# Loads laid out by partition with the masks first, tables ahead of the later one-hot rows, and weight centring and folding moved within VectorE's front

### What is the reference?

```python
# token stage
mask = adj_mat & ~eye
weighted = where(mask, rel_dist, 0)
neighbor_feats = einsum('bij,bjd->bid', weighted, neighbor_embed[ids]) * w_rd
h = concat([atom_embed[ids], neighbor_feats]) @ w1 + b1
h = silu(layernorm(h) * gamma + beta) @ w2 + b2
# attention stage, on x = layernorm(h)
content, values, key_ph = x @ mc_w + mc_b, x @ ve_w + ve_b, tanh(x @ cpe_w + cpe_b) * PI
ctx = cumsum(x @ kce_w + kce_b) / pos
st_ph = tanh(gelu(concat([x, ctx]) @ ksk_w1 + ksk_b1) @ ksk_w2 + ksk_b2) * PI
...                       # phase products summed over the tokens before
h = h + x + (layernorm(combined) * ln_g + ln_b) @ out_w + out_b
# experts
h = h + sum over the best 2 of 8 experts of gelu(xn @ W1[e] + b1[e]) @ W2[e] + b2[e]
```

### Which lines change?

Distances and masks are laid out in memory by partition, so that a partition's part of a batch is one run of 8 KB (distances) or, for a pair's two masks, 4 KB; before, it was four runs of 2 KB and of 512 B. A pair's masks are loaded by one transfer ahead of both its distances, with a semaphore of their own. The first block of constants shrinks from 391 KB to about 167 KB, with a 4 x 4 `pick` in place of a corner of the identity; the rest moves to the `folded` block. TensorE runs seven spin products ahead of the spreading and not the eight before the value products, and makes the tables between the second and the third spread product; VectorE makes one-hot rows 0 and 1, the tables' copy, then rows 2 and 3. Centring of w2, b2 and the value weights goes behind the constants, the folded biases behind pair 0's `h`. In `ORDER` pair 0's first norm comes ahead of both maskings of pair 1.

```diff
--- before.py
+++ after.py
@@ -67,9 +67,9 @@
 
 
 EARLY = [("atom_T1", D + 1, ATOMS), ("neigh_T", D, ATOMS), ("w1a_b1", D + 1, D), ("w1b", D, D),
-         ("w_rd", D, 1), ("part_id", P, 1), ("gamma", P, 1), ("beta", P, 1), ("w2_bd", P, P),
-         ("b2_rows", P, D), ("ident", P, P), ("tri", P, P), ("half_ones", P, NH_)]
-FOLD = [("pp_tok", P, NC * PH), ("deltas", P, W), ("kce_T_bd", P, P), ("ksk1c_bd", P, P), ("ksk1c_dup", D, P),
+         ("w_rd", D, 1), ("part_id", P, 1), ("pick", B, B)]
+FOLD = [("ident", P, P), ("gamma", P, 1), ("beta", P, 1), ("w2_bd", P, P), ("b2_rows", P, D), ("tri", P, P),
+        ("half_ones", P, NH_), ("pp_tok", P, NC * PH), ("deltas", P, W), ("kce_T_bd", P, P), ("ksk1c_bd", P, P), ("ksk1c_dup", D, P),
         ("kce_b", D, 1), ("ksk_b1", P, 1), ("vk_bd", P, VK), ("vk_b", P, VK), ("ln_g", P, 1), ("out_bd", P, P),
         ("ln_b", D, P), ("out_w", D, D), ("out_b", P, D)]
 LATE = [("pp_T", PH, L), ("hop1x_bd", P, P), ("hop1p", PH, P), ("hop_b1", P, 1), ("ksk1x_bd", P, P),
@@ -80,7 +80,7 @@
        ("tie", P, E)]
 
 
-ORDER = ("T0 T0 T0 T1 T0 T1 T0 T0 T1 T0 T1 P0 P0 T1 P0 T1 Q0 P0 T1 W0 P0 Q0 P1 Q0 Q0 P1 Q0 Q0 Q0 Q0 P1 C0 P1 "
+ORDER = ("T0 T0 T0 T0 T1 T1 T0 T0 T1 T0 T1 P0 P0 T1 P0 T1 Q0 P0 T1 W0 P0 Q0 P1 Q0 Q0 P1 Q0 Q0 Q0 Q0 P1 C0 P1 "
          "P1 C0 Q1 C0 Q1 C0 C0 Q1 C0 C0 Q1 C0 C0 X0 Q1 X0 Q1 X0 C1 Q1 X0 X0 Q1 C1 X0 C1 X0 C1 X0 C1 X0 C1 X0 "
          "C1 X0 C1 X0 C1 X0 X0 X1 X0 X0 X1 X0 X0 X0 X1 X0 X0 X0 X1 X0 X0 X1 X1 X1 X1 X1 X0 X1 X1 X1 X1 X1 X1 "
          "X1 X1 X1 X1 X1 X1 X1 X1 X1 X1").split()
@@ -246,6 +246,7 @@
 
         early_in, ids_in, fold_in, late_in, ffn_in = [sem(n + "_in") for n in ("early", "ids", "fold", "late", "ffn")]
         dist_in = [sem(f"dist_in{b}") for b in range(B)]
+        masks_in = [sem(f"masks_in{g}") for g in range(NG)]
         stored = sem("stored")
 
         dve_step, pool_step = sem("dve_step"), sem("pool_step")
@@ -295,15 +296,15 @@
             sp.dma_start(ids_sb, ids).then_inc(ids_in, 16)
             sp.dma_start(early_sb[:, :], early).then_inc(early_in, 16)
 
-            def load(b):
-                sp.dma_start(mask_in[:, b], mask[b].rearrange("(c p) j -> p c j", p=P)).then_inc(dist_in[b], 16)
-                sp.dma_start(dist_sb[:, b], dist[b].rearrange("(c p) j -> p c j", p=P)).then_inc(dist_in[b], 16)
-
-            load(0)
-            load(1)
+            def load_pair(g):
+                at = slice(2 * g * (NC * L // 4), (2 * g + 2) * (NC * L // 4))
+                sp.dma_start(mask_in[:, 2 * g:2 * g + 2], mask[:, at].rearrange("p (b c l) -> p b c l", b=2, c=NC)).then_inc(masks_in[g], 16)
+                for b in (2 * g, 2 * g + 1):
+                    sp.dma_start(dist_sb[:, b], dist[b].rearrange("p (c j) -> p c j", c=NC)).then_inc(dist_in[b], 16)
+
+            load_pair(0)
             sp.dma_start(fold_sb[:, :], folded).then_inc(fold_in, 16)
-            load(2)
-            load(3)
+            load_pair(1)
             sp.dma_start(late_sb[:, :], late).then_inc(late_in, 16)
             sp.dma_start(ffn_sb[:, :], ffn).then_inc(ffn_in, 16)
             sp.wait_ge(S["dist_masked"], 2 * B)
@@ -320,8 +321,8 @@
         def _(pool):
             nc.gpsimd.iota(invpos[:, :], [[1, L]], base=1, channel_multiplier=0,
                            allow_small_or_imprecise_dtypes=True).then_inc(S["pos_set"], 1)
+            nc.gpsimd.memset(spin[:, :], 0.5).then_inc(S["spin_set"], 1)
             nc.gpsimd.memset(ones[:, :], 1.0).then_inc(S["ones_set"], 1)
-            nc.gpsimd.memset(spin[:, :], 0.5).then_inc(S["spin_set"], 1)
             nc.gpsimd.memset(half_pi[:, :], PI / 2).then_inc(S["ones_set"], 1)
             nc.gpsimd.memset(sq[:, :, D:D + 1], EPS).then_inc(S["ones_set"], 1)
             one = xhl[:, :, 2 * D:2 * D + MASK_ROWS].bitcast(F32)
@@ -335,7 +336,7 @@
                 for f in range(NH_):
 
                     b = 2 * g + f
-                    pool.wait_ge(dist_in[b], 32)
+                    pool.wait_ge(masks_in[g], 16)
                     for c in range(NC):
                         diag = mask_sb[:, b, c, c * P:(c + 1) * P].bitcast(I8)
                         nc.gpsimd.affine_select(out=diag, in_=diag, compare_op=ALU.not_equal, fill=0.0, base=0,
@@ -580,18 +581,26 @@
 
             def token(g):
                 if g == 0:
-                    pe.wait_ge(S["ids_set"], 2)
-                    for n in range(B):
+                    def spread(n):
                         nc.tensor.matmul(bank[n][0:ATOMS, :], pick_bf[:, n * ATOMS:(n + 1) * ATOMS], ids_bf[:, :],
                                          start=True, stop=True).then_inc(S["spread_mm"], 1)
+
+                    pe.wait_ge(S["spin_set"], 1)
+                    spin_products(7, 7)
+                    pe.wait_ge(S["ids_set"], 2)
+                    spread(0)
+                    spread(1)
                     pe.wait_ge(S["w1_centred"], 2)
                     nc.tensor.matmul(bank[6][0:ATOMS, 0:D], K["atom_T1"], w1ac[:, :], start=True, stop=True)
                     nc.tensor.matmul(bank[6][0:ATOMS, D:2 * D], K["neigh_T"], w1bc[:, :], start=True,
                                      stop=True).then_inc(S["tables_mm"], 1)
+                    spread(2)
+                    spread(3)
                     pe.wait_ge(S["tables_set"], 1)
+                    pe.wait_ge(S["onehot_set"], 2)
+                if g:
+                    yield
                     pe.wait_ge(S["onehot_set"], 4)
-                if g:
-                    yield
                 for t in range(8):
                     at = (8 * g + t) * P
                     mm = nc.tensor.matmul(b3(5 if g == 0 else 7)[:, t], onehot[:, at:at + P], tables[:, D:2 * D],
@@ -632,7 +641,6 @@
                 mm.then_inc(S["h1t_mm"], 1)
                 yield
                 if g == 0:
-                    pe.wait_ge(S["spin_set"], 1)
                     spin_products(6, 2)
                 pe.wait_ge(S["h1_norm"], g + 1)
                 pe.wait_ge(S["h_mean_set"], g) if g else pe.wait_ge(S["neigh_set"], 2)
@@ -677,9 +685,6 @@
                     pe.wait_ge(S["center_set"], 2 * g)
                 nc.tensor.matmul(bank[2][0:2 * SGH, :], K["sg1_bd"], x_t[:, :], start=True,
                                  stop=True).then_inc(S["sg_mm"], 1)
-                if g == 0:
-                    pe.wait_ge(S["h_set"], 1)
-                    spin_products(8, 5)
                 pe.wait_ge(S["fold_set"], 1)
 
                 def joint(c, i):
@@ -987,7 +992,7 @@
                 dve.wait_ge(ids_in, 16)
                 nc.vector.tensor_copy(ids_bf[:, :], ids_sb).then_inc(S["ids_set"], 1)
                 dve.wait_ge(early_in, 16)
-                nc.vector.tensor_copy(pick_bf.rearrange("k (b a) -> k b a", b=B), bc_rows(K["ident"][0:B, 0:B], ATOMS)).then_inc(S["ids_set"], 1)
+                nc.vector.tensor_copy(pick_bf.rearrange("k (b a) -> k b a", b=B), bc_rows(K["pick"], ATOMS)).then_inc(S["ids_set"], 1)
 
                 nc.vector.tensor_reduce(w_mean[:, 0:1], K["w1a_b1"], AX_X, ALU.add)
                 link(nc.vector.tensor_reduce(w_mean[0:D, 1:2], K["w1b"], AX_X, ALU.add))
@@ -996,6 +1001,19 @@
                 nc.vector.tensor_scalar(w1ac[:, :], K["w1a_b1"], w_mean[:, 0:1], None, ALU.add).then_inc(S["w1_centred"], 1)
                 nc.vector.tensor_scalar(w1bc[:, :], K["w1b"], w_mean[0:D, 1:2], K["w_rd"], ALU.add,
                                         ALU.mult).then_inc(S["w1_centred"], 1)
+                def onehot_rows(n):
+                    dve.wait_ge(S["spread_mm"], n + 1)
+                    nc.vector.tensor_scalar(onehot[:, n * 512:(n + 1) * 512], bank[n][0:ATOMS, :],
+                                            K["part_id"][0:ATOMS, :], None, ALU.is_equal).then_inc(S["onehot_set"], 1)
+
+                onehot_rows(0)
+                onehot_rows(1)
+                dve.wait_ge(S["tables_mm"], 1)
+                nc.vector.tensor_copy(tables[:, :], bank[6][0:ATOMS, 0:2 * D]).then_inc(S["tables_set"], 1)
+                onehot_rows(2)
+                onehot_rows(3)
+
+            def centred_token_weights():
                 halves = K["w2_bd"].rearrange("p (b d) -> p b d", d=D)
                 link(nc.vector.tensor_reduce(w2_mean[:, :], halves, AX_X, ALU.add))
                 link(nc.vector.tensor_scalar(w2_mean[:, :], w2_mean[:, :], 1.0 / D, None, ALU.mult))
@@ -1005,15 +1023,9 @@
                 link(nc.vector.tensor_scalar(shift[:, 0:1], shift[:, 0:1], 1.0 / D, None, ALU.mult))
                 nc.vector.tensor_scalar(b2c_rows[:, :], K["b2_rows"], shift[:, 0:1], None,
                                         ALU.subtract).then_inc(S["w2_centred"], 1)
-                for n in range(4):
-                    dve.wait_ge(S["spread_mm"], n + 1)
-                    nc.vector.tensor_scalar(onehot[:, n * 512:(n + 1) * 512], bank[n][0:ATOMS, :],
-                                            K["part_id"][0:ATOMS, :], None, ALU.is_equal).then_inc(S["onehot_set"], 1)
```

(32 more changed lines are left out.)

### What does the profiler show before the change?

One profiled execution on the slowest core, in us unless ns is written; L12 is line 12 of the kernel. 1 busy time (PEld: TensorE's weight loads), 2 busy tenths in 40 slices (PEclk: granted clock), 3 DMA queues, 4 the chain that ended last, 5 costly groups with the idle time before them and its releaser, 6 DMA issues.

```text
span 178.2 us, 2298 instructions
## 1 busy us (share of the span) xinstructions
PE 148.4 (83%) x782; PEld 89.1 (50%) x782; DVE 121.8 (68%) x348; ACT 76.2 (43%) x126; POOL 15.4 (9%) x41
## 2 busy tenths in 40 slices
PE   0659999998990595798895999978999999789991
PEld 0355565525790212746774935636657454443430
DVE  6977796589788898999898998993324485031011
ACT  2001153374476532873962013726322745635540
POOL 4022220316100440000000000000000000000000
PEclk9999999999997556659998559999999999999999
DMA  5899953000000000000000000000000000002011
GB/s 147 277 393 361 390 233 89 34 0 0 0 4 0 0 0 0 0 4 0 0 4 0 0 0 0 6 0 0 0 4 0 0 0 0 0 4 59 0 29 29
DMA packets 7138, 9.20 MB, mean 52 GB/s; under 512 B 2388, under 2 KB 4436, under 8 KB 7128
## 3 DMA queue, kind: packets, MB, share of 16 engines
q1 hardware_dynamic: 7128, 9.07, 15.1%
HBM read 8.55 MB, written 0.52 MB: 51 GB/s over the span
## 4 chain that ended last, share of the span: by engine, by line
PE 57%; DVE 33%; issue 4%; ACT 4%; POOL 0%; DVEq 0%; ACTq 0%; POOLq 0%
PE bank L925 9%; PE bank L909 5%; PE bank L619 5%; PE bank L571 4%; PE bank L910 4%; PE bank L597 3%; DVE q_sc L1208 3%; DVE invpos L986 2%; PE bank L774 2%; PE bank L610 2%; PE bank L831 2%; PE bank L825 2%; DVE q_sc L1215 2%; DVE onehot L1010 1%; PE bank L686 1%
## 5 line engine op out<-in xcount | busy, mean ns | idle before, releaser
L558 ACT ACTIVATE hid<-bank 128x512 f32<-128x512 f32 x32 | 17.9, 599 | 21.4 <-PE bank L910 21.3
L571 PE MATMUL bank<-spin 128*128 128x512 bf16 x68 | 18.8, 422 | 0.4 <-DVE score L1320 0.4
L925 PE MATMUL bank<-hid,ffn_sb 128*64 128x512 f32 x64 | 16.8, 614 | 0.0
L1335 DVE TENSOR_TENSOR h<-bank,h 128x256 f32<-128x256 f32 x4 | 1.7, 422 | 21.7 <-PE bank L936 21.7
L909 PE MATMUL bank<-xp,w1hi 128*128 128x512 f32 x32 | 14.7, 458 | 0.4 <-ACT xp L542 0.4
L910 PE MATMUL bank<-xp,w1lo 128*128 128x512 f32 x32 | 12.6, 395 | 0.0
L571 PEld LDWEIGHTS bank<-spin 128*128 128x128 bf16 x68 | 7.1, 112 | 10.1 <-issue 4.9
L1020 DVE TENSOR_TENSOR dist_sb<-dist_sb,mask_in 128x1024 f32<-128x1024 f32 x8 | 9.4, 1221 | 3.2 <-POOL mask_in L341 3.2
L1233 DVE TENSOR_TENSOR dist_sb<-bank,early_sb 128x256 f32<-128x256 f32 x16 | 6.0, 420 | 7.8 <-PE bank L779 6.9
L909 PEld LDWEIGHTS bank<-xp,w1hi 128*128 128x128 f32 x32 | 6.0, 188 | 8.6 <-ACT hid L558 4.4
L619 PE MATMUL bank<-dist_sb,neigh 128*64 128x512 f32 x32 | 8.6, 660 | 0.0
(11 more groups left out here) (266 smaller groups left out, 336.3 us busy)
## 6 DMA issues: line engine op xcount, KB each, us to landing
dist_sb<-in_dist SPq DMA_DIRECT2D x4, 1024.0 KB, 11.0
mask_in<-in_mask SPq DMA_DIRECT2D x4, 256.0 KB, 10.2
ffn_sb<-in_ffn SPq DMA_DIRECT2D x1, 816.0 KB, 10.9
fold_sb<-in_folded SPq DMA_DIRECT2D x1, 772.0 KB, 12.5
late_sb<-in_late SPq DMA_DIRECT2D x1, 728.5 KB, 11.5
mask_in<-in_mrows SPq DMA_DIRECT2D x1, 512.0 KB, 4.2
out<-h SPq DMA_DIRECT2D x8, 64.0 KB, 1.7
early_sb<-in_early SPq DMA_DIRECT2D x1, 391.0 KB, 3.1
```

Of the source, the lines that this page charges most:

```text
L558: nc.scalar.activation(hid[:, at % HB], bank[hid_bank[at % 3]][:, :], ACT.Gelu).then_inc(S["hid_set"], 1)
L571: nc.tensor.matmul(bank[i][:, :], spin[:, 0:P], spin[:, :], start=True, stop=True)
L925: mm = nc.tensor.matmul(bank[2][j * D:(j + 1) * D, :], K["e_w2"][:, (e + j) * D:(e + j + 1) * D], hid[:, (at + j) % HB], start=False, stop ...
```

### How long did it take before?

| what | before |
|---|---|
| median of 3 runs | 179.95 us (179.75 to 180.32) |
| the profiled execution's own time | 179.91 us |
| its span in the profile | 178.2 us |
| PE busy | 148.4 us (83%) |
| VectorE (DVE) busy | 121.8 us (68%) |
| ScalarE (ACT) busy | 76.2 us (43%) |
| GpSimd (POOL) busy | 15.4 us (9%) |
| mean granted TensorE clock | 0.914 |

### Faster or slower?

Run time went down by 2.7%.

The changed kernel takes 175.08 us (median of 4, 174.86 to 176.16); beside it the kernel before took 180.13 us. The ratio is 0.973, with a 95% interval of 0.9695 to 0.9765: 5.05 us less. The profiled execution took 175.03 us, with a span of 173.3 us.

What follows compares the result with a forecast made beforehand. The prediction took VectorE to bound the front. The scan starts 1.5 + 0.88 + 1.57 + 1.0 - 1.3 = 3.65 us sooner, so 179.95 - 3.65 = 176.3 us, range 174.3 to 178.7 us.

Steps and rivals of the forecast that it cites:

- what bounds the front is VectorE: Front of the kernel: VectorE masks pair 0 until 17.88 us, then is busy with short waits up to the scan at 41.88 us.
- The tables give little, since the distances set when masking starts: Ahead of the one-hot rows: moving the 1.3 us centring of w2 and b2 away gives little by itself.
- Pair 0 masked 1.5 us sooner: Pair 0's masking on VectorE: done at about 16.4 us, from 1.18 us of waiting removed and 0.3 us for fewer early bytes.
- The wait of 1.18 us for the diagonals: VectorE's second masking batch of pair 0: with masks loaded first, its 1.18 us wait for GpSimd's diagonals goes.
- The folding leaves the path and fills waits: Ahead of the scan: 3.4 us of folding moves earlier, filling waits of 0.88, 1.57 and, in shorter ones, 1.0 us.
- the first term: First number in the sum for the scan's earlier start: pair 0 masked 1.5 us sooner.
- these eight go: TensorE before L686: its eight spin products go, as it no longer waits there for the folding; no size given.
- The rival of a low clock: Clock at 0.50 in 58 to 66 us stays low some 8 us longer, costing 4 us and more: 181.0 us; slower 0.07.
- The seven spin products give a faster first pair: TensorE ahead of the spreading: seven spin products should give it a faster first pair; no size given.

### Why was the prediction right, and where its steps were wrong?

The time was forecast as 3.65 us shorter, and it came out 5.05 us shorter (180.13 to 175.08 us), within the range. The direction and about three quarters of the size were right. But the time was reached in part by luck: the prediction began from "what bounds the front is VectorE", and the chain of waits shows TensorE's line there, from 10.90 to 35.12 us of the kernel before. One step was wrong, and two terms were badly sized.

**Main cause.** The work that sets the end of the front is a line of TensorE's products, which now begins sooner, because the tables are ready sooner, and has no folding and no eight spin products at its end. In the kernel before, TensorE started its neighbour rows at 10.90 us, when the tables were copied; the chain of waits ran through it to 35.12 us and then through ScalarE's squares and VectorE's norm and folding, and TensorE started its value products at 42.02 us, when VectorE had folded the biases. In the changed kernel these starts are 8.34 and 37.06 us: 2.56 and 4.96 us sooner. 4.96 us is the gain of the kernel within 0.1 us, which is closer than such a start tells in general: in four kernels with a part undone the profiled time grew by 0.4 to 0.5 us less than the start moved. Two parts make up the 4.96 us. With folding and spin products both back in their old places, and the new order of tables, centring and one-hot rows and the new loads kept, the value products start at 39.20 us: so these bring 42.02 - 39.20 = 2.82 us, and taking the folding and the eight spin products out of the way brings 39.20 - 37.06 = 2.14 us. The medians say the same: that kernel took 176.98 us, 1.9 us above the changed one. Within the first part, the new order and the new loads don't add: undone one at a time they cost 3.1 and 1.4 us, together more than 2.82, and undoing both was not tried. Nor was the new place of pair 0's first norm ever undone.

**"The tables give little, since the distances set when masking starts": wrong.** This is the step that failed. With the centring of w2 and b2 and all four one-hot rows put back ahead of the tables' copy, the kernel took 178.22 us, 3.1 us of the 5.05 lost again. Masking began at 10.92 us and not 9.53, in both kernels right behind the tables and without a wait, so with the new loads the distances didn't set it. And TensorE stood idle 2.43 us for the tables and started its line 2.71 us later. Not all of the 3.1 us is that wait, as the sixteen distance products of pair 0 also took 5.81 us and not 4.84. The prediction asked what VectorE waits for at the masking. It should have asked what TensorE waits for: the timeline of the kernel before showed 2.30 us of idle time ahead of its first neighbour row, put down to the tables.

**Pair 0 masked 1.5 us sooner: the mechanism right in part, the size too small.** It was 3.74 us (17.88 to 14.14). The wait of 1.18 us for the diagonals went, as forecast. But masking itself began 2.45 us sooner (11.98 to 9.53), where the forecast had 0.3 us: a like wait of 1.14 us ahead of the first batch went too, the tables were done sooner, and the distances had landed, at 419 to 430 GB/s where the kernel before moved 361 to 393 in slices 3 to 5, in about half the packets. Only part of the 3.74 us was worth time. With the old layout and order of the loads back, and semaphores of their own kept for the masks, VectorE waited 0.86 and 1.07 us for distances and not at all for the diagonals; TensorE waited 0.93 us more for pair 0's first norm, and the kernel took 176.49 us, 1.4 us more. The page "DMA: Bandwidth & Descriptors" of the Trainium skill, section "Specifications", names 512 B as the smallest transfer at line rate. The mask rows before were just 512 B and the distances' 2 KB, so by that neither was too small; here runs of 4 and 8 KB still moved more, and what rows of 512 B and of 2 KB reach by themselves no run here shows.

**The folding leaves the path and fills waits: right.** The wait ahead of pair 0's h went from 0.88 us to none, the one ahead of pair 1's norm from 1.57 to 0.65 us. The scan started 4.01 us sooner, against a forecast of 3.65. That the two are close is luck, as the first term was 2.2 us too small; and the scan was not what passed the gain on. With only the eight spin products put back the kernel took 176.85 us: TensorE's own 1.74 us came back, though the order of VectorE's work was unchanged. That these eight go was noted in the prediction and given no price.

**The rival of a low clock: it did not come, but it was close.** The rival was that the clock, low in 58 to 66 us before, would stay low some 8 us longer. With the folding put back and the eight spin products left out, seven of ten executions took 182.21 to 183.43 us, longer than the kernel before; in the one of them with a trace (183.05 us) TensorE was idle 2.56 us and its clock was granted at 0.50 in 42 to 50 us. The other three took 178.51 to 179.72 us. With the spin products put back as well the clock stayed at 1.00 behind 0.73 us of idle time, and the four executions took 176.65 to 178.17 us. These traces and times say that the spin products guard the clock while TensorE waits for the folding, and that they could be left out because the wait went with them; that the idle time alone decides is not shown, as three of ten went without the loss. The page "TensorE: Matmul & The Clock Gate" of the Trainium skill, section "What's actually happening", says that the slow state is the default and that activity releases it; by that rule, the trace agrees. Later in the kernel the clock changed and mattered little: in 50 to 58 us it was 0.87 before and 0.50 after, in 95 to 130 us 0.85 before and 1.00 after, yet the lead over the kernel before, in the rows that answer to each other, was 4.96 us at 45 us, 4.50 at 95 and 4.88 at 125 us.

**"The seven spin products give a faster first pair": not settled.** Pair 0's sixteen distance products took 4.84 us, hardly less than the 4.97 before, and the clock was granted at 0.53 in 11 to 16 us. But without the seven they took 5.64 us in the profiled execution, and the value products started 1.73 us later. The time was 175.53 us, 0.45 us more, and the two sets of times overlap.

### What carries over to other kernels?

Ask of each stage which engine's list runs without a gap to the end, and price a change by when it lets that engine start; here the first wait of TensorE in the timeline, 2.30 us for the tables, was the one to look at first. Filler products, whose results nobody reads, are worth their time only while their engine would be idle: here they cost 1.74 us once the wait that they covered was gone, and with the wait in place the kernel took longer without them than with them. Take both out together. When a part is undone to price it, undo what it was paired with too: the folding alone seemed to cost 8.0 us by the median of all ten times (183.05 against 175.08) and 3.5 us by the three shorter ones, and with its spin products it cost 1.9 us. And look at how the times are spread before one trace is taken for the kernel.

### What did the runs show of the hardware?

GpSimd's two sums of 128 x 512 elements slowed VectorE by the same amount in both places where they fell. Before, they ran beside the scan and its product, which took 2.25 and 1.58 us; in the changed kernel these take 1.21 and 0.69 us, 1.93 us less. But now the sums run beside pair 1's norm. GpSimd's timeline after:

```profile
33.99 1.26 POOL L365 TENSOR_TENSOR x<-h,x 128x512 f32<-128x512 f32 x1
35.33 1.28 POOL L367 TENSOR_TENSOR x<-x,row_bias 128x512 f32<-128x512 f32 x1
```

There VectorE's two steps of 8 elements, begun at 34.11 and 35.51 us, end at 35.28 and 36.63 us, within 0.03 us of GpSimd's ends at 35.25 and 36.61 us. They take 1.17 and 1.12 us and not 0.17: 1.95 us more, so VectorE won nothing by the move. In the runs with the folding back ahead of the scan, the sums were beside the scan again and it took 2.25 us again. The page "SBUF — State Buffer" of the Trainium skill, section "SBUF: two separate sides", calls the port pair of the two engines an exclusive lock, for a VectorE operation with two inputs in SBUF against a GpSimd one that reads it; by that rule, the trace agrees.

TensorE's speed at the start differs between executions of nearly the same code: with the same seven products ahead, two spread products took 0.63 us in three of the profiled kernels, and in the three others they took nearly twice as long (1.09 us for two, or 1.94 us for four). There the granted clock is recorded as 1.00 all the same, so the record at the start of the program doesn't tell the speed. Where they took 0.63 us the granted clock then fell to 0.50 for some 6 us. In the changed kernel (us from the start, TensorE busy, granted clock, DMA share, GB/s):

```profile
6.00:8.00 2.00, 1.42 (x8) 1.00 1.00 414
...
9.00:10.00 1.00, 1.00 (x6) 0.50 1.02 434
...
16.00:17.00 1.00, 1.00 (x6) 1.00 1.07 451
```

Before the fall TensorE had idle stretches of 0.48, 0.58 and 0.25 us, the last up to 8.34 us; from there on it was busy without a gap, through the fall and the 6 us at 0.50. Why the clock falls stays open.
